# A latent block in float32: each pair's 257th key apart, queries first, products of the first layer rearranged

### What is the reference?

```python
x = x + xattn(layernorm(x), ctx_4096)            # x (64, 32, 1024), ctx (64, 257, 1024), float32
x = x + attn(layernorm(x))
x = x + ffn(layernorm(x))

def xattn(Q, K):                                  # H = 16, LKV = 64
    C_q, C_kv = Q @ Wq_d, K @ Wkv_d
    scores = einsum('bnhl,bkl->bhnk', (C_q @ W_qk).reshape(b, n, H, LKV), C_kv) / sqrt(LKV)
    V_up = (C_kv @ Wv_u).reshape(b, nkv, H, HD)
    return einsum('bhnk,bkhd->bnhd', softmax(scores), V_up).reshape(b, n, H * HD)

def attn(x):
    xmid = gelu(transpose(x @ w_down.T + b_down))             # width 128
    h = hydra(hydra(xmid))
    h = xmid + sigmoid(gate1) * xmid + (1 - sigmoid(gate1)) * h
    return x + transpose(h @ w_up.T + b_up)

def hydra(u):
    z, xBC, dt2 = split(u @ in_w.T)
    dt_fw, dt_bw = softplus(dt2[..., :NH] + dt_bias), softplus(flip(dt2[..., NH:]) + dt_bias)
    xs, Bm, Cm = split(silu(causal_conv(xBC, 7 taps) + conv_b))
    y = shifted(scan(xs, dt_fw, -exp(A_log), Bm, Cm)) + shifted(flip(scan(flipped, dt_bw, ...)))
    y = y + xs * repeat(xs @ fcD_w.T + D, HD)
    yz = y * silu(z)
    return (yz * rsqrt(mean(yz ** 2) + 1e-5) * norm_w) @ out_w.T

def ffn(x):                                       # 4 experts of rank 16, the best 2
    gates = softmax(top2(x @ Wr.T))
    return sum_e gates[e] * (x @ A[e].T @ B[e].T) * 4
```

### What was edited?

- The 257th keys of all pairs are one tensor `ctxl` of their own, projected at the start for all pairs at once. GpSimd puts each into its column of `CT` (`put_last`) and collects the probabilities of the 257th keys in `PL` (`keep_last`).
- The weighted sums of 4 pairs share one bank, and the 257th keys' part is added for the 4 pairs at once (`weighted_lasts`), from `PL` turned and spread by VectorE.
- The 256 keys of a pair lie in rows of 16384 bytes and a pad of 256 bytes; every pair but the last is loaded in 2 parts, the last in 4. Before, the first was in 4 parts too.
- The query weights are loaded ahead of the keys, and the queries are made ahead of the first pair's key product.
- Tile 1's down product takes rows that are not normalised and weights that are not centred; a mean correction and a diagonal of 1/std follow. The low-rank part of it is cut in two, and the second is made after layer 1.
- In a layer the softplus takes 8 steps and not 11, VectorE makes all of the decays and products that it shared with GpSimd, the skip term is a product of TensorE's, the scaling of `OWT` is ScalarE's, and the order of the products is another. ScalarE loads its SiLU table by an instruction placed ahead.
- The last 1/std is ScalarE's (Ln and Exp), the gates take 3 steps and not 5, and the filling matmuls are 3 and 1 and not 7 and 2.

The core of the diff:

```diff
--- before.py
+++ after.py
...
+ROW_PAD = 64
...
+GROUP = 4
+LAST_PARTS = ((0, GROUP - 1), (GROUP - 1, GROUP))
 PIECES, PARTS = 4, 2
...
 NBC = CROW + DST
-SP_STEPS = 11
+SP_STEPS = 8
...
-TOP_STEPS, GATE_STEPS = 5, 5
+TOP_STEPS, GATE_STEPS = 6, 3
 DELTA_SCALE = 16.0 / R ** 0.5
-BUSY = {"experts": 7, "gates": 2}
+DROPPED = -1e30
+BUSY = {"experts": 3, "gates": 1}
...
             sp.dma_start(IDENT, d["ident"]).then_inc(const_loaded, 16)
-            sp.dma_start(WKV[:, :, :], d["wkv"]).then_inc(wkv_loaded, 16)
             for t in range(TILES):
                 sp.dma_start(X[:, t, :], d["x"][t]).then_inc(x_loaded[t], 16)
+            sp.dma_start(WQ[:, :, :], d["wq"]).then_inc(query_w_loaded, 16)
+            sp.dma_start(WQK[:, :], d["wqk"]).then_inc(query_w_loaded, 16)
+            sp.dma_start(WKV[:, :, :], d["wkv"]).then_inc(wkv_loaded, 16)
+            def context_rows(i, first, n):
+                row = 2 * KMAIN
+                return d["ctx"][i][:, first * row:(first + n) * row].rearrange("p (e c n) -> p e c n", c=2, n=KMAIN)
...
                 for piece in range(pieces):
-                    sp.dma_start(K[:, i % SLOTS, piece * n:(piece + 1) * n, :, :], d["ctx"][i][:, piece * n:(piece + 1) * n]).then_inc(loaded[piece], 16)
-            load_pair(0)
-            sp.dma_start(WQ[:, :, :], d["wq"]).then_inc(query_w_loaded, 16)
-            sp.dma_start(WQK[:, :], d["wqk"]).then_inc(query_w_loaded, 16)
-            for i in range(1, PAIRS):
+                    sp.dma_start(K[:, i % SLOTS, piece * n:(piece + 1) * n, :, :], context_rows(i, piece * n, n)).then_inc(loaded[piece], 16)
+            sp.dma_start(KL[:, :, :, :], d["ctxl"]).then_inc(lasts_loaded, 16)
+            for i in range(PAIRS):
                 load_pair(i)
...
+            sp.dma_start(INW[:, :], d["inw"]).then_inc(scan_w_loaded, 16)
+            sp.dma_start(TAPB[:, :, :].rearrange("p k c -> p (k c)"), d["taps"].partition_broadcast(P)).then_inc(scan_w_loaded, 16)
+            sp.dma_start(OWT[:, :, :], d["owt"]).then_inc(scan_w_loaded, 16)
+            sp.dma_start(CONSTS[:, P:], d["consts"]).then_inc(const_loaded, 16)
             sp.wait_ge(ct_filled, PAIRS - SLOTS + 1)
             sp.dma_start(WUPN[:, :, :], d["wupn"]).then_inc(mid_w_loaded, 16)
             sp.dma_start(BUPC[:, :], d["bupc"]).then_inc(mid_w_loaded, 16)
-            sp.dma_start(CONSTS[:, P:], d["consts"]).then_inc(scan_w_loaded, 16)
-            sp.dma_start(INW[:, :], d["inw"]).then_inc(scan_w_loaded, 16)
-            sp.dma_start(TAPB[:, :, :].rearrange("p k c -> p (k c)"), d["taps"].partition_broadcast(P)).then_inc(scan_w_loaded, 16)
-            sp.dma_start(OWT[:, :, :], d["owt"]).then_inc(scan_w_loaded, 16)
-            sp.dma_start(BUP[:, :], d["b_up"].partition_broadcast(P)).then_inc(last_w_loaded, 16)
+            sp.dma_start(BUP[:, :], d["b_up"].partition_broadcast(P)).then_inc(mid_w_loaded, 16)
             sp.dma_start(WUP[:, :], d["wup"]).then_inc(last_w_loaded, 16)
...
-            def decays(y):
-                pool.wait_ge(ad_made, y + 1)
-                pool.tensor_tensor(DEC[:, 0, :, :, :], *decays_and_reach(0), ALU.mult).then_inc(dec_made[0], 1)
...
+            def shifts(t):
+                pool.wait_ge(rstd_made, TILES + t + 1)
+                pool.tensor_scalar(SHIFT[:, 0:1], RSTD[:, 1, t:t + 1], 1.0, None, ALU.add)
+                pool.tensor_scalar(SHIFT[:, 1:2], MV[:, t, 0:1], RSTD[:, 1, t:t + 1], -1.0, ALU.mult, ALU.mult).then_inc(taps_and_shift, 1)
...
-            def scaled_products(y):
-                pool.wait_ge(gm_made, y + 1)
-                pool.tensor_tensor(GH[:, 0, :, :, :], *sizes_and_products(0), ALU.mult).then_inc(gh_made[0], 1)
...
+            def put_last(i):
+                if i == 0:
+                    pool.wait_ge(lasts_copied, 1)
+                wait(pool, c_filled, i - 1)
+                pool.tensor_copy(CT[:, i % 2, KMAIN:NKV], CTL[:, i:i + 1]).then_inc(last_put, 1)
+            def keep_last(i):
+                pool.wait_ge(probs_made, i + 1)
+                if i == PAIRS - 1:
+                    pool.wait_ge(plt_filled, PAIRS // GROUP)
+                pool.tensor_copy(PL[:, i:i + 1], PR[:, i % 2, KMAIN:NKV]).then_inc(pl_kept, 1)
+            for i in range(PAIRS + 1):
+                if i < PAIRS:
+                    put_last(i)
+                if i:
+                    keep_last(i - 1)
+                if i == TILE_AT + 4:
+                    rstd(1, 0)
+                if i == TILE_AT + 5:
+                    base(0)
+            weight_sums()
+            pool.wait_ge(scan_w_loaded, 48)
+            pool.tensor_tensor(TAPW[:, :, :], TAPB[:, :, :], INW[:, DIN + P:2 * DIN + NBC].unsqueeze(1).broadcast_to([P, TAPS, P + NBC]),
+                               ALU.mult).then_inc(taps_and_shift, 1)
+            rstd(1, 1)
+            shifts(1)
...
-            rstd(1, 1)
-            base(1)
-            for y in range(LAYERS):
-                decays(y)
-                scaled_products(y)
...
+            def spread_lasts(g, src, first, end):
+                n = end - first
+                shape = [PAIRS, 2, n, QW]
+                return V.tensor_tensor(PD[:, :, first:end, :], src.rearrange("p (a q) -> p a q", a=2).unsqueeze(2).broadcast_to(shape),
+                                       IDENT[0:PAIRS, g * GROUP + first:g * GROUP + end].unsqueeze(1).unsqueeze(3).broadcast_to(shape), ALU.mult)
...
             def keep_ctx(i):
-                dve.wait_ge(ctx_filled, i + 1)
-                t, n = i // PT_PAIRS, i % PT_PAIRS
-                for a in range(2):
-                    at = (2 * n + a) * NB
+                g, n = divmod(i, GROUP)
+                if n < GROUP - 1:
+                    return
+                dve.wait_ge(group_filled, g + 1)
+                for a in range(2) if i < PAIRS - 1 else range(1):
                     for odd in range(2):
-                        last = V.tensor_copy(CTXH[odd * LKV:(odd + 1) * LKV, t, :, at:at + NB],
-                                             CTX_PS[a * LKV:(a + 1) * LKV, 0:QW].rearrange("p (h o b) -> p h o b", o=2, b=NB)[:, :, odd, :])
+                        last = V.tensor_copy(*ctx_places(g, a, odd))
                 last.then_inc(ctx_copied, 1)
...
-            def out_weights():
-                dve.wait_ge(scan_w_loaded, 64)
+            def centred():
+                dve.wait_ge(down_kept, 2)
+                V.tensor_tensor(WN[:, :, 0:NA], WA[:, :, DM:], WMEAN[:, DM:].unsqueeze(1).broadcast_to([P, EC, NA]), ALU.subtract).then_inc(wn_made, 1)
...
+            def row_scales():
+                dve.wait_ge(rstd_made, 2 * TILES)
+                V.tensor_scalar(DIAG[:, :], IDENT, RSTD[:, 1, 1:2], None, ALU.mult).then_inc(scales_made, 1)
+                dve.wait_ge(scales_made, 1)
+                V.tensor_scalar(SHIFTS[:, 1:2], SHIFTS[:, 0:1], RSTD[:, 1, 1:2], None, ALU.mult).then_inc(scales_made, 1)
...
+            def shifted_rows():
+                dve.wait_ge(down_filled, 2)
+                V.scalar_tensor_tensor(HR[:, 1, 0:DM], WMEAN[:, 0:DM], SHIFTS[:, 0:1], CT_PS[1][:, 0:DM], ALU.mult, ALU.add).then_inc(rows_made, 1)
...
                         normalise(1, 0, half, xn2_made)
-            centred(0)
             for half in range(2):
                 add_up(1, half, S_PS[half])
-            centred(1)
             stats(1, 1)
-            dve.wait_ge(rstd_made, TILES + 2)
-            for half in range(2):
-                normalise(1, 1, half, xn2_made)
-            out_weights()
-            for k in range(FT):
-                V.tensor_copy(TURN[:, k, k * NH:k * NH + P], IDENT)
-                last = V.tensor_copy(TURN[:, k, P * (1 - k):P * (1 - k) + NH], small("fcd").rearrange("p (k h) -> p k h", h=NH)[:, k, :])
-            last.then_inc(turn_made, 1)
...
             def softplus(y, step):
-                v, m, na, u, diff, one, den, r, e, ln = (SP[:, n, :] for n in range(10))
-                f = v
...
                     dve.wait_ge(sp_exp, y + 1)
-                    done = V.tensor_scalar(u, e, 1.0, None, ALU.add)
-                elif step == 9:
-                    dve.wait_ge(sp_ln, y + 1)
-                    done = V.tensor_tensor(f, ln, one, ALU.add)
+                    done = V.tensor_scalar(diff, e, 1.0, 1.0, ALU.add, ALU.subtract)
                 else:
                     dve.wait_ge(sp_step, SP_STEPS * y + step - 1)
                     if step == 2:
                         V.tensor_scalar(m, v, 0.0, None, ALU.max)
                         done = V.scalar_tensor_tensor(na, v, -1.0, v, ALU.mult, ALU.min)
                     elif step == 4:
-                        done = V.tensor_scalar(diff, u, 1.0, None, ALU.subtract)
+                        V.scalar_tensor_tensor(kept, diff, 0.0, e, ALU.is_equal, ALU.mult)
+                        done = V.scalar_tensor_tensor(den, diff, 0.0, diff, ALU.is_equal, ALU.add)
                     elif step == 5:
```

(191 more changed lines are left out.)

400 lines of the change are left out of this document (232 added, 168 removed).

### What does the profiler show before the change?

One profiled execution on the slowest core, in us unless ns is written; L12 is line 12 of the kernel. 1 busy time (PEld: TensorE's weight loads), 2 busy tenths in 40 slices (PEclk: granted clock), 3 DMA queues, 4 the chain that ended last, 5 costly groups with the idle time before them and its releaser, 6 DMA issues.

```text
span 300.6 us, 5526 instructions; the slowest of 8 cores (295.1 to 300.6 us)
## 1 busy us (share of the span) xinstructions
PE 262.3 (87%) x2222; PEld 173.8 (58%) x2222; DVE 128.1 (43%) x410; ACT 82.2 (27%) x210; POOL 35.3 (12%) x43
## 2 busy tenths in 40 slices
PE   0579997999899988888999699999999999199995
PEld 0348564655456555555566366656656898199561
DVE  0611442422225422222344055223434789919743
ACT  1013121231122131111121122222222268136542
POOL 6200000000000000000000003000003446803020
PEclk9999999999799999999999899999999999759999
DMA  6999999999999999999999999999997100000003
GB/s 141 308 326 329 317 334 322 333 332 327 327 333 332 327 336 323 350 326 338 332 334 335 332 337 324 337 329 332 337 260 231 43 0 2 0 0 2 0 3 140
DMA packets 13001, 75.68 MB, mean 252 GB/s; under 512 B 1712, under 2 KB 2096, under 8 KB 5296
## 3 DMA queue, kind: packets, MB, share of 16 engines
q1 hardware_dynamic: 12976, 75.32, 73.5%
HBM read 74.27 MB, written 1.05 MB: 251 GB/s over the span
## 4 chain that ended last, share of the span: by engine, by line
DMA 43%; PE 41%; DVE 9%; issue 2%; SPq 2%; ACT 1%; POOL 1%; DVEq 0%; ACTq 0%; POOLq 0%
DMA K<-ctx 38%; PE CT_PS L967 19%; DMA WQK<-wqk 5%; PE CTX_PS L1010 3%; PE S_PS L988 3%; PE PT_PS L999 1%; PE CT_PS L1058 1%; DVE K L639 1%; PE S_PS L1144 1%; PE C_PS L992 1%; DVE K L645 1%; SPq L293 1%; DVE OWT L507 1%; DVE K L612 1%; PE GEN_PS L1024 1%
## 5 line engine op out<-in xcount | busy, mean ns | idle before, releaser
L967 PE MATMUL CT_PS<-K,WKV 128*64 128x257 f32 x1024 | 129.5, 395 | 24.2 <-DMA K<-ctx 24.0
L967 PEld LDWEIGHTS CT_PS<-K,WKV 128*64 128x64 f32 x1024 | 72.2, 138 | 60.9 <-issue 23.7
L469 DVE TENSOR_REDUCE NEGMAX<-S_PS 128x1 f32<-128x257 f32 x32 | 13.6, 426 | 119.2 <-PE S_PS L988 119.2
L803 ACT ACTIVATE PR<-S_PS,NEGMAX 128x257 f32<-128x257 f32 x32 | 15.3, 477 | 93.4 <-DVE NEGMAX L469 93.4
L797 ACT COPY CT<-CT_PS 128x257 f32<-128x257 f32 x32 | 12.0, 375 | 65.0 <-PE CT_PS L967 65.0
L488 DVE COPY CTXH<-CTX_PS 64x32 f32<-64x32 f32 x128 | 24.1, 188 | 5.3 <-PE CTX_PS L1010 1.3
L988 PE MATMUL S_PS<-CT,QB 128*128 128x257 f32 x64 | 22.9, 440 | 0.5 <-issue 0.5
L1010 PE MATMUL CTX_PS<-PT,C 128*64 128x64 f32 (+1 forms) x384 | 22.8, 236 | 0.0
L1010 PEld LDWEIGHTS CTX_PS<-PT,C 128*64 128x64 f32 (+1 forms) x384 | 16.2, 134 | 9.5 <-issue 7.1
L344 POOL TENSOR_TENSOR VE<-MV,EPSC 128x1 f32<-128x1 f32 x4 | 0.9, 237 | 173.5 <-DVE MV L434 173.5
L472 DVE COPY C<-C_PS 128x384 f32<-128x384 f32 x32 | 17.6, 549 | 0.2 <-PE C_PS L993 0.2
(11 more groups left out here) (244 smaller groups left out, 289.0 us busy)
## 6 DMA issues: line engine op xcount, KB each, us to landing
K<-ctx SPq DMA_DIRECT2D x60, 1028.0 KB, 28.5
K<-ctx SPq DMA_DIRECT2D x8, 514.0 KB, 17.6
X<-x SPq DMA_DIRECT2D x2, 512.0 KB, 6.6
out<-XN SPq DMA_DIRECT2D x4, 256.0 KB, 2.1
WA<-wa SPq DMA_DIRECT2D x1, 784.0 KB, 25.4
TAPB<-taps SPq DMA_DIRECT2D x1, 616.0 KB, 7.4
WQ<-wq SPq DMA_DIRECT2D x1, 512.0 KB, 12.6
WQK<-wqk SPq DMA_DIRECT2D x1, 512.0 KB, 15.5
```

The costliest lines, as they stand in the source:

```text
L469: V.reduce_max(NEGMAX[:, i % 2:i % 2 + 1], S_PS[i % 2][:, 0:NKV], AX.X, negate=True).then_inc(max_made, 1)
L803: A.activation(PR[:, i % 2, :], S_PS[i % 2][:, 0:NKV], ACT.Exp, bias=NEGMAX[:, one], scale=1.0, accum_out=SUMS[:, one]).then_inc(exp_made, 1)
L967: last = mm(CT_PS[i % 2][c * LKV:(c + 1) * LKV, 0:NKV], WKV[:, e, :], K[:, i % SLOTS, e, c, :], start=e == 0, stop=e == EC - 1)
```

### How long did it take before?

| what | before |
|---|---|
| time, median of 3 runs (lowest, highest) | 306.04 us (301.51, 310.52) |
| span of the profiled execution | 300.6 us; the 8 cores 295.1 to 300.6 us |
| its own granted clock of TensorE, mean (core 4) | 0.971 |
| busy: TensorE, VectorE, ScalarE, GpSimd | 87%, 43%, 27%, 12% |
| HBM read, mean rate over the span | 74.27 MB, 251 GB/s |
| chain of waits: DMA, TensorE, VectorE | 43%, 41%, 9% |
| start of the last key products `CT_PS` | 230.1 us |
| GELU done, VectorE's first step of layer 1 | about 246.3 us |
| TensorE begins the up product | 285.98 us |

### What was predicted before the run?

The prediction took DMA to bound the key stream to about 189 us, then TensorE. From 301.5 us it took 7, 2.5, 1.5, 4, 2 and 3 to reach 281.5, then 1.5 for layout: 280 us, range 269 to 290.

### Faster or slower?

Faster: a run takes 7.1% less time than it did.

| | before | after |
|---|---|---|
| time, median of 4 runs (lowest, highest) | 303.77 us (300.23, 310.52) | 280.41 us (279.04, 283.68) |
| span of the profiled execution, slowest core | 300.6 us | 277.3 us |
| spans of the 8 cores | 295.1 to 300.6 us | 276.2 to 277.3 us |
| mean granted clock of that core | 0.971 | 0.995 |
| last key product starts, over the 8 cores | 223.7 to 230.1 us | 216.4 to 218.0 us |

The change makes the kernel faster: the ratio of the times is 0.929, interval 0.924 to 0.934. On the slowest core the span falls by 23.3 us: 12.1 us lie ahead of the last key product (230.1 to 218.0), 11.2 us behind it (70.5 to 59.3). Some 5 of the 12.1 us are core 4 of before alone, whose last key product came at 230.1 us where the seven others had 223.7 to 226.8; those seven gain 6.2 to 9.3 us there.

A forecast was written before the change was run, and what follows sets the result against it.

The forecast's parts named there:

- The key stream: Loading and multiplying of keys: TensorE bounds it from about 189 us, so less TensorE work per pair gives 7 us.
- a better layout: Key loads: aligned, padded key rows may raise DMA's rate; 3% would be 6 us, 1.5 us was taken.
- scaling of the output weights: Tail after the keys: this scaling leaves VectorE's chain, 2.5 us less.
- not normalising tile 1: Tail after the keys: the second tile is no longer normalised ahead of its down product, 1.5 us less.
- the wait and the long sum: Layer 1: skip to TensorE and GpSimd's products to VectorE remove the 2.33 us wait and part of 2.57 us; net 3 us.
- the clock: Tail: with VectorE's wait gone, the stretch at a granted clock of 0.53 should shrink, 2 us less.
- shorter steps: Tail: shorter softplus and gates, 3 us less together.
- Layer 2: Second layer: moving the skip to TensorE and GpSimd's products to VectorE gives net 1 us, besides a shorter softplus.
- Queries first: Start of the kernel: making queries ahead of the keys costs little, since the stream is DMA-bound behind them.

### Why the time was right and part of the reasons wrong

The prediction was 280 us (269 to 290), and the kernel takes 280.41 us. The forecast of a gain of over 2% held. That it hit to half a microsecond is partly luck. Two of its terms had the wrong cause, the key stream's and most of layer 1's. It took off 8.5 us for the keys, where the slowest core gained 12.1, and 13 us for all behind them, where that core gained 11.2. The errors cancelled.

- **The key stream.** The prediction said that from 189 us on TensorE bounds the keys, so that less work for TensorE per pair gives 7 us, and it took only 1.5 us for a better layout. This is the step that failed. A typical core's keys ended 6.6 us earlier, the slowest core's 12.1 us, and nearly all of it is the layout. With the old rows of 257 keys put back in the changed kernel, and TensorE still relieved, the last key products started at 223.5 to 228.0 us, about as before the change (223.7 to 230.1). With TensorE's work put back instead they started at 216.9 to 219.6 us, against 216.4 to 218.0 us. That TensorE was busy for 39.78 of 40 us before the change was true, but it didn't set the end. In the kernel before, the last part of the keys landed at 228.0 us on core 4 and at 221.6 to 225.1 us on the others, only 1.2 to 3.2 us ahead of the start of the last key product.
- **The slowest core.** The prediction was read from core 4 alone, whose last key product came 3.3 to 6.4 us later than the other cores', and its whole stretch without a wait was taken for a property of the kernel. The other cores had spans of 295 to 297 us. After the change the cores lie within 1.1 us; with rows of 257 keys they spread again, over 4.6 us.
- **The way to layer 1.** Taking the scaling of the output weights off VectorE (2.5 us) and not normalising tile 1 (1.5 us) were to give 4 us; 2.7 us were measured from the last key product to the layer's first step. The scaling is only 0.48 us of work: the rest of its 2.52 us was a stall beside GpSimd's addition of rows.
- **Layer 1.** The prediction had 3 us for the wait and the long sum, 2 us for the clock, and part of 3 us for shorter steps; 8.3 us were measured. It read the pause of 2.33 us as a wait for GpSimd's products. It was VectorE standing still beside GpSimd's bias additions: with those additions only begun later in the kernel before, the sums of 2.56 us took 0.41 us and the stretch fell from 24.6 to 21.8 us, and on the one core whose clock also stayed at full to 19.1 us. That is 5.5 of the 8.3 us; the last 2.8 us (skip term on TensorE, shorter softplus, new order, GpSimd's other operations) were not taken apart. That GpSimd makes no products and no bias additions is not needed for the gain: with both given back to it in the changed kernel, two VectorE operations stood still again for 0.7 and 2.0 us, and the stretch grew only from 16.3 to 17.3 us.
- **The clock.** That removing TensorE's idle time would keep its clock up was right. Before, TensorE was busy for 5.43 of 10 us from 250 us on, and then had a clock of 0.53, near the 1.2 GHz level; after, it is busy for 9.92 of 10 us and has full clock. The busy share alone doesn't tell which it will be: with GpSimd's additions begun later, one core was busy for 7.51 of 10 us at full clock and another for 7.76 at 0.66.
- **Layer 2 and the end.** One us and a share of the softplus were forecast for layer 2; it took 0.2 us more. Neither of GpSimd's bias additions lay in it before. Why the shorter steps gave nothing there was not taken apart. The part behind the up product gained 1.8 us.
- **Queries first** was forecast to cost little. It wasn't tried alone; the changed kernel's chain of waits reaches its first key product at 24.9 us and 49% of that chain is DMA's loads of keys, so nothing speaks against that.

The main causes of the outcome are thus two. First, the keys' parts of 8192 instead of 8224 bytes, loaded at 339 instead of 332 GB/s. On one chip the changed kernel took 282.1 us with parts of 8192 bytes (without the pad) and 289.2 us with the old rows, 7.1 us more; on the slowest core of the profiles it is 10.2 of 23.3 us. Second, a shorter first layer, 8.3 us on a typical core: 5.5 us of it come from VectorE no longer standing still beside GpSimd's long additions and from TensorE's clock, which then stays at full. The cause of the other 2.8 us is not shown.

The stall fits the Trainium skill, "SBUF — State Buffer", section "SBUF: two separate sides": VectorE and GpSimd have one pair of ports in common, held for a whole instruction by whoever starts first, while the other is blocked; a VectorE operation with two inputs in SBUF is among those that need it. The trace agrees: a sum of two inputs that takes 0.42 us alone lasts until GpSimd's addition of 2.5 us ends.

### What carries over to other kernels?

Look at how long one shape of operation takes in different places: 0.42 us here and 2.56 us there is a stall, and a neighbour on GpSimd that ends at the same moment names it. Try GpSimd's long two-input operations where VectorE has nothing to do that the path waits for. Where a stream is bound by DMA, look at the share of its engines: at 0.95 there was something to gain here, by parts of 8192 bytes, and relieving the engine that takes them gave next to nothing. Look at all cores before the slowest core's backlog is read as the bound; an engine at 99% busy can be behind and still not be the limit.
